# Count build: the loop over the later tiles of a range takes one tile a step instead of two

**Profile.** How to read it: one execution, slowest core, us unless ns; L and a number is a source line. 1 busy time by engine, 2 the same in 40 slices (tenths; PEclk the granted TensorE clock), 3 DMA queues, 4 the chain that set the end, 5 groups by cost and what they waited for, 6 DMA issues and landing times. The chain is left out here.

```text
span 3892.9 us, 77470 instructions
## 1 busy us (share of the span) xinstructions
PE 2822.2 (72%) x25782; PEld 2061.5 (53%) x25865; DVE 3015.0 (77%) x6680; ACT 1341.7 (34%) x2574; POOL 1344.6 (35%) x1107
## 2 busy tenths in 40 slices
PE   0068989871384186077499997699999499949995
PEld 0046656651121022022399996366665399949995
DVE  6989999976897897899577774655554599968887
ACT  0035555550252153054299993233333000000000
POOL 0046656653785785777000000355554000000000
PEclk9999999985697598599599997899999599979997
DMA  8947777774695386288377760222222134313331
GB/s 309 380 143 194 220 193 208 212 203 152 195 295 172 105 294 200 72 287 264 103 217 225 218 208 21 71 68 69 68 65 51 36 106 108 91 46 89 88 92 42
DMA packets 450040, 601.44 MB, mean 154 GB/s; under 512 B 88559, under 2 KB 337348, under 8 KB 449278
## 3 DMA queue, kind: packets, MB, share of 16 engines
q1 hardware_dynamic: 405694, 464.95, 40.8%
q0 software_dynamic: 34752, 69.15, 6.1%
q10 hardware_dynamic: 9216, 62.44, 3.9%
HBM read 359.75 MB, written 230.82 MB: 152 GB/s over the span
## 5 line engine op out<-in xcount | busy, mean ns | idle before, releaser
L1136 PE MATMUL psum<-a_probs,z 128*65 128x512 f32 (+1 forms) x1050 | 447.9, 560 | 143.3 <-DVE a_probs L1069 143.2
L496 POOL DMA_INDIRECT slots<-h,idx x256 | 442.0, 1726 | 254.3 <-DMA h<-recs 181.8
L1104 ACT ACTIVATE a_tops<-a_tops,a_s_low 128x1024 f32<-128x1024 f32 (+2 forms) x300 | 284.0, 947 | 568.1 <-DVE a_tops L1060 568.1
L876 POOL DMA_INDIRECT slots<-bc_rec,idx x400 | 387.2, 968 | 253.0 <-ACT bc_rec L836 150.6
L1717 DVE TENSOR_SCALAR rp_hot_dst<-rp_ramp,slot_key 128x696 bf16<-128x696 f16 x900 | 298.6, 401 | 223.7 <-PE psum L1861 223.7
L1136 PEld LDWEIGHTS psum<-a_probs,z 128*65 128x65 f32 x1050 | 122.3, 138 | 469.4 <-DVE a_probs L1069 298.5
L1694 POOL DMA_INDIRECT rp_fetch<-piece_rows,slot_row x288 | 282.9, 982 | 237.0 <-PE psum L1861 177.7
L1060 DVE SCALAR_TENSOR_TENSOR a_tops<-table,a_s_rest,big 128x1024 f32<-128x1024 f32 (+2 forms) x300 | 306.8, 1023 | 32.4 <-DMA big<-shift_rows 32.4
L1069 DVE SCALAR_TENSOR_TENSOR a_probs<-a_tops,a_counts 128x1024 f32<-128x1024 f32 (+2 forms) x300 | 288.1, 962 | 0.8 <-issue 0.4
L1789 ACT ACTIVATE rp_msg<-psum 128x192 bf16<-128x192 f32 (+1 forms) x456 | 175.3, 385 | 304.5 <-PE psum L1835 298.5
L1530 PE MATMUL psum<-ep_msg,ep_hot_dst 128*90 128x131 f32 x1800 | 258.7, 279 | 8.0 <-ACT ep_msg L1456 7.7
(11 more groups left out here) (467 smaller groups left out, 6509.3 us busy)
## 6 DMA issues: line engine op xcount, KB each, us to landing
a_counts<-edge_counts SPq DMA_DIRECT2D x150, 512.0 KB
slots<-big ACTq DMA_DIRECT2D x60, 1012.5 KB
ep_rec<-slots SPq DMA_DIRECT2D x60, 1012.5 KB
edge_counts<-bc_counts SPq DMA_DIRECT2D x12, 3125.0 KB
hot_rows<-ep_hot_src SPq DMA_DIRECT2D x300, 96.0 KB, 4.5
sp_hot_src<-hot_rows SPq DMA_DIRECT2D x300, 96.0 KB, 2.0
sq_hot_src<-hot_rows SPq DMA_DIRECT2D x300, 96.0 KB, 1.9
recs<-bc_rec SPq DMA_DIRECT2D x100, 270.0 KB
```

The costliest lines, as they stand in the source:

```text
L496: pool.indirect_dma_start(k.slots, bass.IndirectOffsetOnAxis(k.idx[:, at:at + 1], 0), self.rows[y][:, t, :], None).then_inc(self.scattered ...
L876: pool.indirect_dma_start(k.slots, bass.IndirectOffsetOnAxis(k.idx[:, first + t:first + t + 1], 0), rec[:, j, t, :], None).then_inc(scatte ...
L1104: nc.scalar.activation(tops[:, cols], tops[:, cols], ACT.Exp, bias=s_low[:, s:s + 1])\
L1136: last = nc.tensor.matmul(sums[:, a:b], k.z[:, s, 0:D + 1], probs[:, a:b], start=s == 0, stop=True, skip_group_check=True)
```

**Old kernel.**

| | before |
|---|---|
| median of three runs | 3893.76 us (3886.02 to 3897.25) |
| profiled execution | 3894.65 us |
| span of the profile | 3892.9 us |
| VectorE busy over the span | 3015.0 us (77%) |
| TensorE matmul busy over the span | 2822.2 us (72%) |
| first one-hot of the count build | 217.94 us |
| VectorE busy, 400 to 600 us | 93.15 and 90.57 us per 100 us |
| TensorE busy, 400 to 600 us | 91.43 and 88.29 us per 100 us |
| VectorE idle before a one-hot, 220 to 850 us | 45.0 us in 33 waits |
| last one-hot of the count build starts | 851.89 us |

**Computes.**

```python
def gat_layer(h, src, dst, W, b, aW, ab):
    z = h @ W.T + b
    zs, zd = z[src], z[dst]
    e = leaky_relu(concat([zs, zd], -1) @ aW.T + ab, 0.01)[:, 0]
    m = segment_max(e, dst, num_segments=3125)
    ex = exp(e - m[dst])
    alpha = ex / segment_sum(ex, dst, 3125)[dst]
    return segment_sum(alpha[:, None] * zs, dst, 3125)

x = layernorm(x + three_gat_layers(x, src, dst, ...))
x = layernorm(x + edge_mlp_mean(x, edge_attr_64, ...))
x = layernorm(x + relational(x, edge_type_8, ...))
x = layernorm(x + signed_gcn_twice(x, edge_weight, ...))
```

**Patch.** MORE goes from 2 to 1: a step of the loop makes and multiplies one tile, and its buffers are half as long. The step count of a range is now the number of tiles behind the sixth, at least one, where it was half of that rounded up, at least one; the integer halving and its two conversions are gone. The word that packs the first tile and the step count has ten bits for the count instead of nine.

```diff
--- before.py
+++ after.py
@@ -56,12 +56,12 @@
 GROUP = GROUP_WIN * WIN
 NGROUP = N // GROUP
 COLS = NT * WIN
-PACK = 512
+PACK = 1024
 CUTS = (0, 512, 1536, 2560, N)
 NQ = len(CUTS) - 1
 BANK = 512
 PAD_TILES = 8
-LEAD, NEXT, MORE = 4, 2, 2
+LEAD, NEXT, MORE = 4, 2, 1
 SLOPE = 0.01
 EPS = 1e-5
 ZROW = D + 2
@@ -545,7 +545,7 @@
         tile_no, tile_no_i = sb("tile_no", [P, ET]), sb("tile_no_i", [P, ET], INT32)
         first_t, first_t_i = sb("first_t", [P, 2]), sb("first_t_i", [P, 1], INT32)
         part, ends = sb("part", [P, ET]), sb("ends", [P, 4])
-        pair_i, row = sb("pair_i", [P, 1], INT32), sb("row", [1, 3, NWIN])
+        row = sb("row", [1, 3, NWIN])
         ramp_i, base_i = sb("ramp_i", [P, COLS], INT32), sb("base_i", [P, NWIN], INT32)
         src_i, dst_i = sb("src_i", [P, ET], INT32), sb("dst_i", [P, ET], INT32)
         src, dst, hi, window = (sb(n, [P, ET]) for n in ("src", "dst", "hi", "window"))
@@ -615,10 +615,7 @@
                 chain.link(v.tensor_tensor(ends[:, 3:4], ends[:, 1:2], ends[:, 2:3], ALU.subtract))
 
                 static = float(LEAD + NEXT)
-                chain.link(v.tensor_scalar(ends[:, 3:4], ends[:, 3:4], float(MORE) - static, float(MORE), ALU.add, ALU.max))
-                chain.link(v.tensor_copy(pair_i[:, :], ends[:, 3:4]))
-                chain.link(v.tensor_scalar(pair_i[:, :], pair_i[:, :], 1, None, ALU.arith_shift_right))
-                v.tensor_copy(ends[:, 3:4], pair_i[:, :]).then_inc(ranges_ready, 1)
+                v.tensor_scalar(ends[:, 3:4], ends[:, 3:4], 1.0 - static, 1.0, ALU.add, ALU.max).then_inc(ranges_ready, 1)
                 dve.wait_ge(ranges_in, 16)
                 chain.link(v.scalar_tensor_tensor(row[:, 2, :], row[:, 0, :], float(PACK), row[:, 1, :], ALU.mult, ALU.add))
                 chain.link(v.tensor_copy(win_bounds[:, :], row[:, 2, :]))
@@ -698,17 +695,17 @@
         def window_range(eng, at):
 
 
-            word = eng.value_load(win_bounds[0:1, at:at + 1], min_val=PACK * 0 + 1, max_val=PACK * ET + ET // MORE)
+            word = eng.value_load(win_bounds[0:1, at:at + 1], min_val=PACK * 0 + 1, max_val=PACK * ET + ET)
             bound = "edge_keys bounds it"
-            first = nc.s_assert_within(word >> 9, 0, ET, skip_runtime_bounds_check_because=bound)
-            return first, nc.s_assert_within(word & (PACK - 1), 1, ET // MORE, skip_runtime_bounds_check_because=bound)
+            first = nc.s_assert_within(word >> 10, 0, ET, skip_runtime_bounds_check_because=bound)
+            return first, nc.s_assert_within(word & (PACK - 1), 1, ET, skip_runtime_bounds_check_because=bound)
 
         def block_count(eng):
 
 
             done = nc.alloc_registers("blocks", engines=(eng.engine,))
             nc.regs_mov(done, 1)
-            return done, lambda: nc.snap(done, engines=(eng.engine,), min_val=1, max_val=1 + NWIN * ET // MORE)
+            return done, lambda: nc.snap(done, engines=(eng.engine,), min_val=1, max_val=1 + NWIN * ET)
 
         with nc.Block() as block:
             @block.vector
```

**Predicted.** VectorE, busy 90 to 93%, was taken to bound the count build, TensorE close at 88 to 91%. Savings of 54 + 1 less 33 us of stops gave 22 us, less a late-load part: 3878 us, range 3850 to 3906.

**After the run.** Run time went up by 1.0%.

The kernel became slower: 3934.37 us median (3927.02 to 3940.71, 7 runs) against 3894.7 us (3886.02 to 3899.2, 8 runs), a ratio of 1.0104, 95% interval 1.009 to 1.0117. The forecast was 3878 us with a range up to 3906.

What follows compares the result with a forecast made beforehand.

Steps and rivals of the forecast that it cites:

- the counting: Count build: 158 later tiles stay of 250, 92 empty ones go, and some 33 ranges need a second step.
- the size of the stop: VectorE waits for TensorE in some 33 second steps: 0.5 us with TensorE close, 1 us on average, 33 us.
- the worth of the saving: Count build: 92 empty tiles at 0.59 us of VectorE time each, some 54 us of work leaving the stage.
- late loads: Loads arriving late keep a part of the 22 us gain; the part was given no size of its own.
- VectorE's stops behind TensorE: Count build: the existing 32.6 us in 12 waits stay, since TensorE itself had waited there for an edge-attribute load.
- 54 + 1 - 33 = 22 us: Count build: 54 us from empty tiles, 0.6 us from three small key operations, less 33 us of new stops.
- The sentence on how the kernel could become slower: TensorE a range behind in most ranges; 33 stops over 2 us each, 72 against 55 saved, 3911 us; slower: 0.19.

**Why the prediction was wrong.**

The main cause of the 40 us: with one tile a step and one buffer for these tiles, a range that needs eight tiles makes VectorE wait, before the eighth, until TensorE has taken the seventh of the same range; in steps of two both were made without a wait between them. With a second buffer for the second step alone, and everything else as in the changed kernel, the time fell from 3950.1 to 3897.0 us on one chip, that is to the 3899.9 us of the kernel before there. With two steps forced on all 125 ranges, at the old number of tiles, the kernel took 348 us more than before.

- Right: the counting. The prediction derived 158 later tiles in place of 250 and 33 second steps from the edge count and the range ends; the trace shows 158 and 33. Right as well that the steps share one buffer and that VectorE stops there.
- Wrong, the size of the stop: it took 0.5 us where TensorE is close behind and 1 us on average, 33 us in all. In the trace no stop in front of a second step was under 0.90 us, the mean was 2.09 us (68.9 us in 33), and behind each stood another 0.60 us or more, 1.13 us on average (37.2 us), of which the prediction had nothing. Measured by taking the wait away, it cost 1.6 us net for each second step (53.0 over 33). The two idle times together, 3.2 us for each, are more than that: with the wait gone, the stops in front of the ranges' first later tiles rose from 23.2 to 51.6 us.
- Wrong, the worth of the saving: it counted the 92 tiles at VectorE's full 0.59 us, 54 us, less a part for late loads. The work did leave, 62 us by the busy times, but without the wait inside a range the kernel was only level with the one before (ratio 0.9995): 56.1 us less work and 52.6 us more idle time. With 125 tiles fewer and no second step at all (which leaves 33 tiles out of the counts) the gain was 31 us, 0.24 us a tile; there VectorE's stops behind TensorE, which the prediction had left at 32.6 us, grew to 59.0. Here VectorE, busy 90 to 93% in the middle of the stage beside TensorE at 88 to 91%, did not carry the stage alone. The prediction named both shares and then priced the saving at VectorE's full time per tile; this is the larger of its two errors. That the 92 tiles gave 3 us where 0.24 us each would be 22 is not explained by a run; 22.2 us of idle time still stood in front of and behind the 33 second steps.
- The two errors together: 54 + 1 - 33 = 22 us of gain were forecast. Measured: about 3 us of gain without the wait (3899.9 to 3897.0, inside the noise), and 53 us that the wait takes, a loss of 50.2 us on that chip; on the first chip the loss was 39.7 us.
- Left out, the clock: where VectorE stops, TensorE has to stop next. It waited 36.5 us in 33 places for the eighth tile, and its granted clock over the stage fell from 0.95 to 0.87. The kernel with a second buffer for the second step alone and the one whose later tiles use two buffers in turn have the same products, and TensorE was busy 553.5 and 540.2 us in them against 589.6 us in the changed one. How the 53 us divide between the stops themselves and the slower products behind them was not separated.
- The sentence on how the kernel could become slower had the right way (a stop of over 2 us in each of 33 ranges, 3911 us), and the mean stop was indeed over 2 us. Its reason, that TensorE is a whole range behind in most ranges, held in 11 of the 33: there TensorE had not begun the range's products when the seventh tile was ready, and the stops were 2.5 to 5.5 us, 36.5 us in all. In the others TensorE was closer and VectorE still stood. In the stop that ends at 235.8 us VectorE's seventh tile was ready at 234.45, TensorE began on it at 235.01, straight behind the six static ones, and VectorE stood for 1.31 us and TensorE for 1.15 us. The stop has a floor that the prediction's 0.5 us lies under: in the shortest, 0.90 us, TensorE came to the tile within 0.15 us, took 0.43 us for it, and VectorE began again 0.32 us later.

The Trainium skill, "Perfetto Trace Analysis", section Identifying the Most-Contended Engine, says to optimise the engine with the highest occupancy first. Here that was VectorE, and taking a tenth of its work away gave a ratio of 0.9995; looser waits between the engines, with the buffers taken in turn at the same number of tiles, gave 0.9944. The rule is not refuted by this: with 125 tiles and every second step gone the ratio was 0.9919, but 75 us of VectorE's work bought only 31 us.

**What to carry to other kernels.**

When the step of a producer and consumer loop is made smaller to save padding, count the handshakes it adds inside one unit of work and give each its own buffer: with one buffer, every added step was a full round trip between two engines here, 1.6 us net, against at most 0.59 us for the padding tile it saves. Price saved work by what the stage gives back, not by the engine's time per item, when a second engine is nearly as busy. If a buffer is halved by the change, spend the freed half on a second buffer: here that turned a loss of 1% into a gain of 0.6% with the memory of before. Most of that gain goes with the looser wait across ranges, which the kernel before has as well; the kernel before with twice the buffers was not measured.

**What the runs showed that was not expected.**

- A stop is followed by a second idle stretch that the profile puts down to no other engine. In the changed kernel VectorE stood at least 0.60 us between the last one-hot of a second step and the first of the next range, in all 33; with the buffers taken in turn, the 21 second steps without a stop had 0.23 us on average there. Between these two one-hots lie the loop's registers and branch and the load of the next range's word from SBUF. The Trainium skill, "Advanced Engine Details and Errata", section Sequencer Loop, says that the sequencer puts engine instructions into a queue and runs control instructions itself, while others can be queued. The traces fit that: with a stop at least 0.60 us came out in the changed kernel, and without one nothing at all in ten cases, as if the control work were hidden behind queued one-hots. No run took the control work away by itself. What the longer of these stretches (up to 3.1 us) consist of was not found.
- A loop that keeps two engines in step can hold TensorE's clock down for a whole stage. With two steps in every range its granted clock was 0.76 over 972 us, and its busy time 762 us for the same products that took 568 us at 0.95.
